# Feature interactions on one core: dense copy in one-tile pieces, loads five tiles ahead, other load order in the first group

## What was changed

The dense copy is issued for each tile (128 rows of 512 bytes), behind that tile's store. `AHEAD` is 5: in the steady part the load of tile t+5 follows the store of tile t and waits for the store of tile t-3. In the first group, slots 0 to 2 are loaded again (tiles 8 to 10) right behind their own stores, each after a wait for that store to land; slots 3 to 5 issue no load, and slots 6 and 7 issue those of tiles 11 and 12.

```diff
-AHEAD = 6
+AHEAD = 5
...
-    dense_g = dense.rearrange("(g b) n -> g b n", g=groups)
-    out_g = out.rearrange("(g b) n -> g b n", g=groups)
+    dense_t = dense.rearrange("(t p) n -> t p n", p=P)
...
+            def store(g, u):
+                sp.wait_ge(packed[u % 2], START + earlier(g, u) + 1)
+                sp.dma_start(out_t[g * SLOTS + u][:, 0:row_w], row_buf[:, u, :]).then_inc(stored[u], 16)
+                sp.dma_start(out_t[g * SLOTS + u][:, row_w:], dense_t[g * SLOTS + u]).then_inc(dense_copied, 16)
+
             def group(g, first=False, last=False):
                 for u in range(SLOTS):
-                    sp.wait_ge(packed[u % 2], START + earlier(g, u) + 1)
-                    sp.dma_start(out_t[g * SLOTS + u][:, 0:row_w], row_buf[:, u, :]).then_inc(stored[u], 16)
-                    if not (first and u + AHEAD < SLOTS or last and u + AHEAD >= SLOTS):
+                    store(g, u)
+                    if first and u < SLOTS - AHEAD:
+
+                        load(g, u + SLOTS)
+                    elif not (first and u + AHEAD < 2 * SLOTS - AHEAD or last and u + AHEAD >= SLOTS):
                         load(g, u + AHEAD)
-                sp.dma_start(out_g[g][:, row_w:], dense_g[g]).then_inc(dense_copied, 16)
...
-            sp.wait_ge(dense_copied, 16 * groups)
+            sp.wait_ge(dense_copied, 16 * tiles)
```

## The computation

```python
# sparse: (16384, 26*128) f32, dense: (16384, 128) f32
emb = sparse.reshape(16384, 26, 128)
gram = jnp.einsum('bfd,bgd->bfg', emb, emb)
interactions = gram[:, _IU, _JU]        # 325 pairs f < g
return jnp.concatenate([sparse, interactions, dense], axis=1)   # (16384, 3781)
```

## Where the time went without the edit

| what | value |
|---|---|
| median of 3 runs | 1212.06 us (1211.83 to 1216.19) |
| profiled execution: its own time | 1213.29 us |
| profiled execution: span | 1211.5 us |
| busy: PE, PEld, ACT, DVE, POOL | 68%, 64%, 42%, 37%, 36% |
| mean DMA rate | 385 GB/s |
| issue to landing, median: store | 26.1 us (1826.5 KB) |
| issue to landing, median: load | 21.7 us (1664.0 KB) |
| SyncE waiting at line 99 for a store to land | 670.1 us, 88 times |
| SyncE waiting at line 104 for GpSimd's packing | 119.3 us, 14 times |

### Profiler output for the unedited kernel

The page is one execution under the profiler, slowest core; times in us unless marked ns, Lnnn a source line. Parts: engine busy times, 40 slices in busy tenths (PEclk is TensorE's granted clock), DMA queues, the critical chain, the costliest instruction groups (busy, mean ns, idle before and its releaser), DMA issues.

```text
span 1211.5 us, 81259 instructions
## 1 busy us (share of the span) xinstructions
PE 825.2 (68%) x36096; PEld 778.2 (64%) x36096; DVE 448.4 (37%) x642; ACT 504.7 (42%) x769; POOL 439.4 (36%) x3206
## 2 busy tenths in 40 slices
PE   4687676766776677766775767667667676776762
PEld 4677666666666666666675757567667666665662
DVE  2344333433433333333333333334343343433331
ACT  2355343433434444443444434434344343443431
POOL 0354333433433334334333333333333433433342
PEclk8899888888989888888888888988898898887986
DMA  9599999979999999999999999999899999999997
GB/s 391 227 396 405 424 414 367 419 296 423 415 358 419 351 420 387 399 416 349 418 386 393 417 361 418 357 403 418 306 423 366 411 424 367 418 354 418 414 365 271
DMA packets 53515, 466.05 MB, mean 385 GB/s; under 512 B 4352, under 2 KB 20736, under 8 KB 20736
## 3 DMA queue, kind: packets, MB, share of 16 engines
q1 hardware_dynamic: 53504, 465.91, 95.6%
HBM read 226.49 MB, written 247.79 MB: 391 GB/s over the span
## 4 chain that ended last, share of the span: by engine, by line
DMA 67%; SPq 21%; PE 6%; issue 3%; POOL 1%; ACT 0%; DVE 0%; POOLq 0%; DVEq 0%
DMA out_dram<-row_buf 65%; SPq L104 16%; SPq L99 5%; PE turned_ps L131 3%; DMA row_buf<-sparse_dram 2%; PE gram_ps L146 2%; SPq L107 1%; POOL row_buf L249 1%; ACT gram L218 0%; DVE gram_rows L181 0%; DVE emb_t L176 0%; SPq L112 0%; ACT emb_t L209 0%; SPq L103 0%; SPq L98 0%
## 5 line engine op out<-in xcount | busy, mean ns | idle before, releaser
L131 PE MATMUL turned_ps<-ident,row_buf 128*128 128x128 f32 x3328 | 516.5, 326 | 333.6 <-DMA row_buf<-sparse_dram 321.5
L249 POOL COPY row_buf<-gram_rows 128x25 f32<-128x25 f32 (+24 forms) x3200 | 438.7, 202 | 755.2 <-DVE gram_rows L181 755.2
L131 PEld LDWEIGHTS turned_ps<-ident,row_buf 128*128 128x128 f32 x3328 | 477.8, 172 | 352.3 <-issue 342.6
L209 ACT COPY emb_t<-turned_ps 128x384 f32<-128x384 f32 x512 | 281.0, 549 | 530.1 <-PE turned_ps L131 529.5
L176 DVE COPY emb_t<-turned_ps 128x512 f32<-128x512 f32 (+1 forms) x512 | 319.2, 643 | 313.7 <-PE turned_ps L131 312.0
L146 PEld LDWEIGHTS gram_ps<-emb_t 128*32 128x32 f32 x32768 | 300.4, 109 | 60.9 <-issue 49.7
L146 PE MATMUL gram_ps<-emb_t 128*32 128x25 f32 x32768 | 314.0, 193 | 32.6 <-issue 15.2
L181 DVE STREAM_TRANSPOSE gram_rows<-gram 128x800 f32<-128x800 f32 x128 | 129.4, 1011 | 430.1 <-ACT gram L218 430.1
L218 ACT COPY gram<-gram_ps 128x400 f32<-128x400 f32 x256 | 222.4, 869 | 148.1 <-PE gram_ps L146 144.2
L209 ACT ACT_TABLE_LOAD x1 | 1.3, 1283 | 9.6 <-PE turned_ps L131 9.6
L192 DVE MEMSET emb_t<- 128x768 f32 x2 | 1.4, 698 | 1.3 <-PEq L262 1.2
## 6 DMA issues: line engine op xcount, KB each, us to landing
out_dram<-row_buf SPq DMA_DIRECT2D x128, 1826.5 KB, 26.1
row_buf<-sparse_dram SPq DMA_DIRECT2D x128, 1664.0 KB, 21.7
out_dram<-dense_dram SPq DMA_DIRECT2D x16, 512.0 KB
```

The lines of the kernel that those rows point to most:

```text
L131: last = nc.tensor.transpose(at, row_buf[:, u, f * D:(f + 1) * D], ident[:, :])
L209: nc.scalar.copy(dst, src).then_inc(gathered[c % TBANKS], 1)
L249: last = nc.gpsimd.tensor_copy(row_buf[:, u, at:at + NL - f], gram_rows[u % 2][:, f, f + 1:NF])
```

## Measured

The edit cost 1.4% of the run time.

The changed kernel took 1231.79 us in the median of 4 runs (1224.41 to 1233.85), the kernel before 1212.82 us beside it. The ratio is 1.014, with a 95% interval of 1.0094 to 1.0187: the change makes the kernel slower by 1.4%. The profiled execution took 1231.19 us and has a span of 1229.4 us.

A forecast was written before the change was run, and what follows sets the result against it. The prediction took the kernel to be bound by its transfers, with only about 53 us of idle DMA time to win back: 1212 - 22 (seams) - 6 (start) - 4 (end) = 1180 us, range 1167 to 1204.

The forecast's parts named there:

- the lead of five tiles: Steady part: five tile times, about 46 us, cover 21.7 us of landing and an estimated 20 us of compute; tight, should hold.
- The rival: Strongest way to a slower kernel: costlier small copies or stores waiting for compute, adding 38 us, about 1218 us; slower 0.07.
- costlier small copies: Rival's first mechanism, in the queue: 128 small copies each cost 0.3 us more than their share of the big one.
- a tight lead: Rival's second mechanism: one tile less ahead makes stores wait for compute; the rival adds 38 us over 128 tiles.
- The seams' idle time: Behind each group's eight-tile dense copy: about 29 us of idle DMA time, of which one-tile pieces win back 22 us.
- a smaller last piece: At the kernel's end, where DMA idles 3.4 and 5.4 us: a last dense piece of one tile saves about 4 us.
- The start: Between 36 and 60 us, 13.7 us of DMA idle: loading tiles 8 to 10 behind stores 0 to 2 gains 6 us net.

## Afterwards

### Why the prediction was wrong

**What made the kernel slower: the lead of five tiles.** The forecast was 1180 us; measured were 1231.79 us. With everything else of the change kept and the lead put back to six, the kernel took 1203.93 us, 0.9954 of the kernel before, instead of 1.014: the lead alone costs 22 us within this change. With the lead of five alone put into the kernel before, it took 1221.76 us, 1.0089 of before. The lead had been held for tight but enough: five tile times, "about 46 us", against 21.7 us for a load to land, an estimated 20 us of compute, and a queue that would become shallower. This is the step that failed, by three terms. A load took 23.3 us to land, not 21.7 or less. The compute took 22.3 us, not 20, because the products of a tile wait until the next tile has landed and been turned. And 1.6 us pass from the end of packing to the next load's issue, behind the store and its dense piece. The sum is 47.2 us, or 9.44 us a tile, and 9.49 were measured; with lead six the kernel reaches 9.27 us.

Told as the loop that it is, with the stage that works one tile ahead taken off: a load lands after 23.6 us (over the loads with all their updates), the tile before it is packed 12.7 us later, and the next load goes out 1.6 us after that, 37.9 us for four tiles. Four periods of 9.27 us are 37.1 us. The shortfall of 0.8 us is small, but it is paid again on every turn of four tiles. With the landing and the compute of the kernel before (21.7 and 12.4 us) the loop would have been 35.7 us and would have fitted, so the longer landing, 1.9 us, is the larger part of what was missing. A second test bears on the loop: with 3 us of packing taken out (the pairs then not the right ones) and the lead still five, the kernel took 1206.3 us, 0.9968 of before, and a load's landing rose to 25.8 us. The waits for packing are no measure of the loss: there were 126 of them, 868.5 us in all, in the changed kernel, and 126, 860.8 us in all, in this faster one.

**The rival was named, with 7% for any slower outcome.** Of its two mechanisms, costlier small copies and a tight lead that "makes stores wait for compute", it was the second. Its 1218 us was 1180 plus 38 us, and both parts were off: the rest of the change came to about 1204 us and the lead to 22 us, so that it lies near the measured time is partly luck.

**The seams' idle time was there and went, but was worth little.** 22 us were counted back from the idle DMA time behind each group's dense copy, and 4 us from a smaller last piece. The issue that was held for 13.76 us is gone, and in the run with one-tile pieces alone the share of busy DMA time between 124 and 1160 us rose from 0.97 to 1.01. That run took 0.997 of the kernel before (0.9956 to 0.9984), about 4 us for the seams and the end together. The cause was seen rightly; the size failed, because idle time of the DMA engines was taken one for one as time of the kernel. By the pages of the profile, the recorded time of the packets in that run rose from 1158 to 1177 us (97.8% of 1203.6) for the same bytes, so most of the idle time that went came back as longer packets. The semaphore updates say where: a transfer raises its semaphore 16 times, once for each share, and in the kernel before the last update came 6.3 us (loads) and 6.8 us (stores) behind the 15th in the median. When a held issue ended, fifteen shares had been through with their work for up to 6.4 us, but the last still had 3.1 us or more. This fits idle time that costs nothing because it lies on engines that are ahead; no run tests it apart from the rest. The Trainium skill, in "Perfetto Trace Analysis", section "What "DMA-bound" means", lists "Specific DMA engines" among the things that a kernel bound by DMA can be bound on. The updates fit that, with 9.22 to 9.27 us a tile in three kernels, but the trace doesn't name the engine.

**The start was worth next to nothing.** 6 us were counted for the early loads of tiles 8 to 10. The DMA share between 36 and 60 us rose from 0.43 to 0.71. Yet with the old rule of the first group put back the kernel took 1.0132 of before, against 1.014 for the whole change; and at the lead of six the change with its early loads took 0.9954, against 0.997 for the small dense pieces without them. Both differences are smaller than their intervals.

**The cost of small copies**, the other half of the rival, was rightly left out of the sum: with them alone the kernel is not slower.

**What stays open** is why the shorter lead makes a load land later and the last share move on at 9.49 us a tile. In the changed kernel each transfer's issue (between 150 and 1100 us) had ended 13.0 us or more before the last share of the one ahead of it landed, so that share was never seen without work; in the kernel before the least was 3.1 us. A fixed bound of 9.22 to 9.27 us set by the last share and a pace of 9.49 us set by the loop don't go together without a further cause, and no run here shows it. Open is also why one share of each transfer is slower. That it is always the same one is inferred from its steady lag, and not shown by a name in the trace.

### What to carry to other kernels

Before a prefetch lead is shortened, measure the loop from a load's issue through landing, compute and store back to the next load's issue, in medians from the trace, and hold it against lead times tile period at the pace that is hoped for. A stage that works one tile ahead of the next takes a whole period off that lead. Leave room for the landing to change with the order of issue: here it went from 21.7 to 23.3 us, while 0.8 us in four tiles decided. Where transfers are spread over 16 engines, look at the time of the last update of a semaphore against the 8th before idle DMA time is counted as a gain; a share of 1.00 with a rate that doesn't rise says that the time of the packets has grown, and not the work done.

### What was not expected of the hardware

- From about 100 us on, one of the 16 shares of each load and store landed well behind the others: 6.3 us behind the 15th in the median for loads in the kernel before, 12.8 us in the changed one, and 11.4 us with no dense copy at all. In the kernel before the lag of the stores issued in the first 60 us was still 0.1 to 1.2 us; it then grew to 9.6 us at tile 23, and fell back at each large dense copy.
- While that lag builds up, the 8th share of a store moves on at 8.85 us a tile (tiles 0 to 16, changed kernel with lead six), and later at the last share's 9.27 us.
- A packet's recorded time can differ for the same bytes: stores' packets took 564 ns in the mean before and 581 ns after the change, while their median stayed at 546 ns. So the DMA share was 0.98, against 0.97 before, in a kernel whose rate had fallen from 391 to 386 GB/s between 124 and 1160 us.
